# Input pieces requested earlier and summed in halves, and GpSimd's two jobs exchanged, in a deformable convolution pass

### What is the reference?

```python
x = x + _L0_conv_ref(_gn(x), ...)       # binary convolutions, three batch norms
x = x + _L1_conv_ref(_gn(x), ...)       # _gn: group norm, 32 groups

def _L1_conv_ref(x, dw_w, dw_b, om_w, om_b, vp_w, vp_b, op_w):   # C = 64, G = 8, K = 9
    value = xf @ vp_w.T + vp_b                       # xf: x as rows of pixels
    om_in = conv_depthwise_3x3(x, dw_w) + dw_b
    om = om_in @ om_w.T + om_b                       # 8 groups x 9 taps x (y, x, mask)
    # each tap: bilinear sample of value at pixel + tap + offset, zero outside
    sampled = sum over four corners of gather(value) * weight
    out = einsum('nhwgk,nhwgkc->nhwgc', mask, sampled)
    return out @ op_w.T
```

### What does the change do?

Pieces 0 and 1 of a pair are requested in steps 9 and 12, two pairs ahead of the pair being worked on; pieces 2 and 3 in steps 2 and 4, one pair ahead. VectorE sums one half of a piece in each of steps 0 to 7. GpSimd's depthwise additions stand ahead of its merge in each step. SyncE's loop over the pairs is written out, as the first and last pairs differ.

```diff
-        LOAD_AT = (0, 1, 3, 5)
-        SUM_AT = (1, 2, 4, 6)
+        LOAD_AT = {2: (1, 2), 4: (1, 3), 9: (2, 0), 12: (2, 1)}
+        HALVES = 2 * PIECES
...
-                    wait(sp, y_ok, PIECES * q + k - 1)
+                    wait(sp, y_ok, 2 * (PIECES * q + k - 1))
...
-                    if not last and j in LOAD_AT:
-                        load_piece(i + 1, LOAD_AT.index(j))
+                    if j in LOAD_AT:
+                        ahead, k = LOAD_AT[j]
+                        if i + ahead < pairs:
+                            load_piece(i + ahead, k)
...
-                for j in range(NT):
-                    step(0, j, True, False)
-                with sp.Fori(1, pairs - 1) as i:
+                for k in range(2):
+                    load_piece(1, k)
+                for i in range(pairs):
                     for j in range(NT):
-                        step(i, j, False, False)
-                for j in range(NT):
-                    step(pairs - 1, j, False, True)
+                        step(i, j, i == 0, i == pairs - 1)
...
-                def sum_piece(q, k):
+                def sum_half(q, h):
+                    k, at = h // 2, slice(BNP * h, BNP * (h + 1))
+                    part = slice(BNP * (h % 2), BNP * (h % 2 + 1))
...
-                        if j in SUM_AT:
-                            sum_piece(i + 1, SUM_AT.index(j))
+                        if j < HALVES:
+                            sum_half(i + 1, j)
...
                 def step(i, j, first, last):      # GpSimd
+                    n = near(i, j, 4, first, last)
+                    if n:
+                        depthwise(*n)
                     n = near(i, j, 1, first, last)
                     if n:
                         merge(*n)
-                    n = near(i, j, 4, first, last)
-                    if n:
-                        depthwise(*n)
```

More of the change, by code:

```diff
@@ L894, in _ @@
             def _(dve):
-                def sum_piece(q, k):
-                    at = slice(PIECE * k, PIECE * (k + 1))
-                    yk = y[:, bass.ts(q % 2, 1), at].rearrange("p a f -> p (a f)")
+                def sum_half(q, h):
+                    k, at = h // 2, slice(BNP * h, BNP * (h + 1))
+                    part = slice(BNP * (h % 2), BNP * (h % 2 + 1))
+                    yh = y[:, bass.ts(q % 2, 1), at].rearrange("p a f -> p (a f)")
                     dve.wait_ge(xl_in[k % 2], 4 * 16 * (PIECES // 2 * q + k // 2 + 1))
-                    dve.scalar_tensor_tensor(out=yk, in0=yk, scalar=ab3[:, 1:2], in1=x3h[:, k % 2, :],
+                    dve.scalar_tensor_tensor(out=yh, in0=yh, scalar=ab3[:, 1:2], in1=x3h[:, k % 2, part],
                                              op0=ALU.add, op1=ALU.add).then_inc(b3_ok, 1)
-                    dve.wait_ge(b3_ok, PIECES * q + k + 1)
-                    dve.scalar_tensor_tensor(out=yk, in0=l2h[:, k % 2, :], scalar=ab3[:, 0:1], in1=yk,
+                    dve.wait_ge(b3_ok, HALVES * q + h + 1)
+                    dve.scalar_tensor_tensor(out=yh, in0=l2h[:, k % 2, part], scalar=ab3[:, 0:1], in1=yh,
                                              op0=ALU.mult, op1=ALU.add).then_inc(y_ok, 1)
-                    dve.wait_ge(y_ok, PIECES * q + k + 1)
+                    dve.wait_ge(y_ok, HALVES * q + h + 1)
                     dve.tensor_copy(spare[:, :], cst[:, 0, 0:1])
-                    for c in range(2):
-                        part = slice(PIECE * k + BNP * c, PIECE * k + BNP * (c + 1))
-                        dve.bn_stats(bn3[:, 2 * k + c, :], y[:, bass.ts(q % 2, 1), part].rearrange("p a f -> p (a f)")).then_inc(bn3_ok, 1)
+                    dve.bn_stats(bn3[:, h, :], yh).then_inc(bn3_ok, 1)
                 def channel_stats(q):
-                    dve.wait_ge(bn3_ok, 2 * PIECES * (q + 1))
+                    dve.wait_ge(bn3_ok, HALVES * (q + 1))
                     dve.tensor_copy(spare[:, :], bn3[:, 0, 0:1])
@@ L993, in step @@
                               near(i, j, 4, first, last), near(i, j, -2, first, last))
-                for k in range(PIECES):
-                    sum_piece(0, k)
+                for h in range(HALVES):
+                    sum_half(0, h)
                 channel_stats(0)
```

### Where does the old version spend its time?

The page is one execution under the profiler, slowest core; times in us unless marked ns, Lnnn a source line. Parts: engine busy times, 40 slices in busy tenths (PEclk is TensorE's granted clock), DMA queues, the critical chain, the costliest instruction groups (busy, mean ns, idle before and its releaser), DMA issues. The chain is left out here.

```text
span 3468.4 us, 117020 instructions
## 1 busy us (share of the span) xinstructions
PE 2841.3 (82%) x47624; PEld 2298.9 (66%) x47624; DVE 1938.6 (56%) x2922; ACT 2020.8 (58%) x4321; POOL 1857.6 (54%) x1450
## 2 busy tenths in 40 slices
PE   4888567777279899898989898898989899898993
PEld 2555345555168677777868777776767777776882
DVE  3554412222366667666666766666676666666661
ACT  1222123322177677777767776676767777776870
POOL 0000000000268677777867777686767777785870
PEclk9999878888699999999989999999999999999996
DMA  4555388787346666666666565656566665656552
GB/s 107 147 143 143 82 205 205 197 198 201 104 136 182 184 177 179 185 179 180 178 189 180 174 180 172 186 166 182 164 190 184 175 192 168 181 174 180 169 175 73
DMA packets 477013, 586.79 MB, mean 169 GB/s; under 512 B 175768, under 2 KB 420960, under 8 KB 476512
## 3 DMA queue, kind: packets, MB, share of 16 engines
q1 hardware_dynamic: 358240, 488.14, 51.2%
q10 hardware_dynamic: 118272, 91.76, 8.2%
HBM read 351.92 MB, written 201.14 MB: 159 GB/s over the span
## 5 line engine op out<-in xcount | busy, mean ns | idle before, releaser
L1251 PE MATMUL acc_p<-abuf,vbd 128*32 128x102 f32 (+7 forms) x27648 | 1093.2, 333 | 57.6 <-DMA abuf<-weight_scratch 49.2
L1251 PEld LDWEIGHTS acc_p<-abuf,vbd 128*32 128x32 f32 (+1 forms) x27648 | 906.9, 144 | 243.9 <-DMA abuf<-weight_scratch 59.0
L1088 ACT ACTIVATE dwt<-xp,wts 128x224 f32<-128x224 f32 x2016 | 800.0, 482 | 106.4 <-ACT wst L1111 101.1
L164 PE MATMUL cv<-cin,wb 128*64 128x392 bf16 x6912 | 633.6, 347 | 159.7 <-DMA cin<-sg 159.7
L960 DVE TENSOR_TENSOR pr<-mh_p,ht 128x864 f32<-128x864 f32 x672 | 668.9, 1050 | 23.2
L164 PEld LDWEIGHTS cv<-cin,wb 128*64 128x64 bf16 x6912 | 440.0, 115 | 347.1 <-issue 107.8
L1230 PE MATMUL win_p<-pr,smat 128*128 128x160 f32 x4032 | 611.2, 306 | 8.4 <-POOL pr L1046 8.4
L1043 POOL TENSOR_TENSOR pr<-pr 128x576 f32<-128x576 f32 x224 | 316.7, 1414 | 516.0 <-DVE pr L960 516.0
L1230 PEld LDWEIGHTS win_p<-pr,smat 128*128 128x128 f32 x4032 | 557.1, 191 | 28.7 <-POOL pr L1046 8.8
L1029 POOL TENSOR_TENSOR dwt<-dwt 128x896 f32<-128x896 f32 x224 | 498.9, 2227 | 4.7 <-ACT dwt L1088 4.7
L1172 PE MATMUL om_p<-wts,omin 64*64 64x216 f32 x3584 | 410.1, 372 | 2.4 <-issue 2.4
(11 more groups left out here) (137 smaller groups left out, 2540.3 us busy)
## 6 DMA issues: line engine op xcount, KB each, us to landing
abuf<-weight_scratch SPq DMA_DIRECT2D x1568, 120.0 KB, 2.6
weight_scratch<-wst ACTq DMA_DIRECT2D x224, 400.0 KB, 3.4
xt<-x SPq DMA_DIRECT2D x128, 392.0 KB, 8.6
rows_scratch<-vsb SPq DMA_DIRECT2D x224, 128.0 KB, 2.6
vbd<-rows_scratch SPq DMA_DIRECT2D x896, 32.0 KB, 2.5
cin<-sg SPq DMA_DIRECT2D x128, 203.0 KB, 3.5
x_scratch<-xt SPq DMA_DIRECT2D x64, 392.0 KB, 5.5
y<-x SPq DMA_DIRECT2D x64, 392.0 KB, 3.7
```

What stands on the lines that cost most here:

```text
L164: mm = pe.matmul(cv[c][64 * h:64 * h + 64, 0:CN], wb[:, layer, j, k, :], cin[:, u, r:r + CR, k % 3:k % 3 + W], start=(k == 0 and j == 0), ...
L1088: ins = act.activation(dwt[:, j % 2, k, :].rearrange("p (r w) -> p r w", w=W), image[:, r:r + BR, k % 3:k % 3 + W], ACT.Identity, scale=dw ...
L1251: mm = pe.matmul(acc_p[32 * (2 * s + b):32 * (2 * s + b) + 32, 0:TN].rearrange("p (k w) -> p k w", w=W)[:, k0:k1 + 1, x0:x1], vbd[0:K, 1 - ...
```

### How fast was the old version?

| What | us |
|---|---|
| Time, median of three runs (range) | 3484.58 (3480.43 to 3488.9) |
| Profiled execution: its own time | 3470.21 |
| Profiled execution: span | 3468.4 |
| TensorE matmuls busy in the span | 2841.3 (82%) |
| VectorE busy | 1938.6 (56%) |
| ScalarE busy | 2020.8 (58%) |
| GpSimd busy | 1857.6 (54%) |
| Mean granted TensorE clock | 0.93 |
| Depthwise additions L1029, L1031, L1033, L1036, mean of one, 2000 to 2150 | 2.23, 1.31, 0.89, 0.78 |
| Merge additions L1043, L1046, mean of one, whole span | 1.41, 1.45 |
| One plain step: windows start on TensorE, and in the next step | 2004.47, 2014.57 |
| Same step: last tap of ScalarE done | 2012.43 |
| Same step: next first merge addition starts | 2014.79 |

### What did the forecast say?

TensorE was taken to bound the last pass, busy nearly all of each undisturbed step. Of 18.4 us lost per pair 3 us stay: 15 x 15.4 = 231 us off 3484.6 gives about 3255 us, 3200 to 3340 eight times in ten.

### What happened to the run time?

The kernel now needs 5.7% less time.

| | Before | After |
|---|---|---|
| Time, median us (lowest to highest) | 3483.03 (3480.43 to 3488.9) | 3284.96 (3281.87 to 3287.8) |
| Ratio to before, 95% interval | | 0.9429 (0.9413 to 0.9445) |
| Span of the profiled execution, us | 3468.4 | 3283.3 |
| Mean length of a pair in the last pass, us | 153.6 | 141.3 |

A forecast was written before the change was run, and what follows sets the result against it.

The forecast's parts named there:

- The steps with sums are long because VectorE waits for data requested one step earlier: Last pass, where the next pair's pieces are summed: VectorE holds a sum for requested data, 10.22 us at 2055.70.
- TensorE waits because VectorE's read of the projection stands behind the sum: Last pass: that read frees the tile TensorE writes next; TensorE's wait for this is 98.1 us between 1400 and 3300.
- 18.4 us per pair are lost in seven steps: Last pass, 2039.56 to 2127.58: seven steps take 88.02 us against 69.6 undisturbed; 277 us over 15 pairs.
- 3 us per pair are left for late pieces and queues: Last pass: allowance kept back from the 18.4 us per pair, as queues do not become emptier.
- The late pieces: Pieces 2 and 3 gain one step of lead, so may come a little late behind the store at step 2.
- A half piece holds VectorE 1.8 us: Estimate against 3.15 us for a whole piece; fits into some 3.3 us VectorE waits for the projection per plain step.
- GpSimd's new order gains little: Last pass: depthwise additions start about 2012.4, merge ends near 2020.7, windows due near 2024.5; 3.8 us are left.
- the ring: Windows, copy, taps, depthwise, merge, windows limit every step: 1.2 us more in 224 steps, about 3500 us; slower 0.04.

### Why was the prediction right in direction, and 30 us too fast?

The main cause of the gain is the lead of the requests. With every piece requested only one step ahead again, and all else as changed, the kernel took 3487.7 us, where the changed kernel takes 3285.0 us and the one before 3483.0 us. Before, VectorE stood 25.5 us per pair in front of a sum whose data had been requested one step earlier, and TensorE lost about 13 us per pair behind that: 8.3 us waiting for VectorE's copy of the offsets, 2.3 us for ScalarE's copy of the applied bands, 2.7 us in issue (for nothing that the profile shows). Nearly all of this is gone (0.5 us in issue is left), while 4.3 us of new wait for the bands (the sampling weights read back from device memory) came in. So TensorE's idle time fell from 16.3 to 7.7 us per pair. A pair became 12.3 us shorter; the other 3.7 us are busy time of TensorE, which fell from 137.2 to 133.5 us per pair (2841.3 to 2786.6 us in the span). The granted clock was 0.96 from 1000 to 1900 us before and 0.99 after. Before, it fell to its half level (1.2 GHz) at 2060.35 us, while TensorE stood still 4.50 us for the offsets, and ten offset products behind that took 1.93 us. At the full level (2.4 GHz) ten took 1.08 us, as at 2001.31 us in the kernel after:

```profile
2060.89 0.37 PE L1167 MATMUL misc<-wts,xp 64*64 64x64 f32 x2 [4.50 <-DVE oms L941]
...
2062.03 1.93 PE L1172 MATMUL om_p<-wts,omin 64*64 64x216 f32 x10
```

```profile
2001.31 1.08 PE L1172 MATMUL om_p<-wts,omin 64*64 64x216 f32 x10
```

From 1100 to 3000 us, 268 of 2768 offset products ran at the half level before, at 567 ns each against 349 ns, and none of 3008 after; their mean over the span went from 372 to 350 ns, 33 us or 2 us a pair. The kernel after has low stretches too, but they fall on the products with the bands, which took 355 ns there against 332 ns at the full level.

Point by point:

- *The steps with sums are long because VectorE waits for data requested one step earlier.* Right. With early requests and whole pieces, summed in one step each as before, the kernel took 3292.1 us; the halves are not needed for it.
- *TensorE waits because VectorE's read of the projection stands behind the sum.* This step failed. With the read moved ahead of the sum the kernel before still took 3468.5 us (0.3% less). The waits of the kernel before had said so: TensorE's 98.1 us from 1400 to 3300 us were ended by VectorE's copy of the offsets, L941, and not by the read, L967. The prediction named late offsets only as a delay of ScalarE and the bands. A VectorE that waits in order holds up the next step's offsets as well, and for these there is one buffer too. The size came out well all the same, since it was taken from the length of the steps and not from this path.
- *18.4 us per pair are lost in seven steps.* Nearly right: against the 9.6 us of steps 9 to 13 the mean pair lost 18.6 us there.
- *3 us per pair are left for late pieces and queues.* This is the term that was too small: of the 18.4 us, 12.3 us were gained and 6.1 us were not. In steps 1 to 7, 4.3 us stay above 9.6 us a step, and the seven others grew by 2.0 us, from 67.9 to 69.9 us. The late pieces were not it: they cost VectorE 0.6 us per pair, all at the first sum of piece 2, which the prediction had called a little late. It was the queues, and what they cost is the wait for the bands, 7.2 us per pair against 2.9 us before. A store and the four loads of a piece, 1.4 MB together, go out in one step (2 and 9). The band that is written next could in one case be read back 8.05 us after its request, not 2.95 us as in a plain step; in the mean it landed after 6.7 us. Three steps after the requests, steps 5 and 12 pay for it (12.4 and 12.0 us). The prediction had looked only at the steps that sum, and the request moved to step 9 made a new wait in step 12, where there was none. With those two stores one step earlier the kernel took 3234.0 us, and 4.5 us per pair of the wait were left; what of that comes from the loads alone, no run took away.
- *A half piece holds VectorE 1.8 us.* Too small: its additions and statistics took 2.7 us in the median, and 3.4 us with GpSimd's old order. It fits into a step even so, and cost nothing that was seen.
- *GpSimd's new order gains little; as a ring of waits it could cost the whole gain.* The first is right and the ring did not come: with the old order put back the kernel took 3282.8 us, and with the new one TensorE waited 0.2 us for the merge in 1800 us. The ring's price was not added up right: 1.2 us in each of 224 steps is 269 us, which gives about 3520 us and not 3500 us.

The sum was 15 x 15.4 = 231 us; by the profiles it is 15 x 12.3 = 185 us, and by the medians 198 us. The 13 us between these two are luck: the profiled execution of the kernel before was that much quicker than its median, and so the time was missed by 30 us and not by some 45.

The rule behind the missed term is in the Trainium skill, "DMA: Bandwidth & Descriptors", section "Issuing engines are not separate DMA queues": transfers run on the same 16 DMA engines and interleave whichever engine started them. The trace agrees: the bands are written from ScalarE's queue and were still held up by transfers that SyncE had issued, 8.05 us against 2.95 us.

### What carries over to other kernels?

Where a wait for data stands in an in-order engine, ask how many steps ahead it is requested before asking how long its work is: here two pieces requested two steps ahead and two requested four and five steps ahead, all in place of one, gave the whole gain, and halving the work nothing that could be told from the noise. Moved transfers take their load on the DMA engines with them: look at what leaves in the same step as the new request, and at the round trip through device memory that has to pass beside it. Read the releaser in a row of waits literally; it names the instruction that was late, and moving another one changes little.

### What did the runs show of the hardware that was not expected?

- The time of VectorE's additions went as much with what GpSimd did beside them as with the number of their columns. The second addition of a sum took 1.03 us on 784 columns and 0.63 us on 392 columns where no addition of GpSimd ran beside it (38 of 64 in the kernel before, 8 of 128 in the one after). Beside GpSimd it took 1.31 to 2.80 us, 2.10 us in the median, on 784 columns (26 of 64), and 0.90 to 1.39 us, 0.91 us in the median, on 392 (120 of 128). Before, most sums came right after a wait, with GpSimd idle, and took the short time; with the data there in time nearly all of them meet GpSimd. The Trainium skill, "SBUF — State Buffer", section "SBUF: two separate sides", says that a VectorE operation with two inputs in SBUF and a GpSimd operation that reads SBUF shut each other out of a shared pair of ports. The times agree with it; that it is the ports is not shown by a run.
- VectorE's busy time rose by 69 us (1938.6 to 2007.5 us) while the kernel became 198 us shorter.
